# Four layers of graph attention: layer 1's attention bias as contraction rows, and V, half of q and a key product inside the attention

### What is the reference?

```python
def _L0_gnn_ref(x, adjacency, W_q, b_q, W_k, b_k, W_v, b_v, w_g, b_g):
    ...
    scores = jnp.einsum('bihd,bjhd->bhij', Q, K) / jnp.sqrt(jnp.float32(hd))
    a = x @ w_g[:D]
    c = x @ w_g[D:]
    soul_bias = a[:, :, None] + c[:, None, :] + b_g
    scores = scores + (soul_bias + jnp.log(adjacency + EPS))[:, None, :, :]
    attn = jax.nn.softmax(scores, axis=-1)
    out = jnp.einsum('bhij,bjhd->bihd', attn, V).reshape(B, N, D)
    return out + x
...
def _L1_gnn_ref(feats, adj_mat, fc_w, fc_b, q_w, q_b, k_w, k_b):
    ...
    feat_proj = jnp.einsum('bnh,oh->bno', feats, fc_w) + fc_b
    q = jnp.einsum('bnh,oh->bno', feat_proj, q_w) + q_b
    k = jnp.einsum('bnh,oh->bno', feat_proj, k_w) + k_b
    logits = q + jnp.swapaxes(k, 2, 1)
    ...
    return out + feats
```

### What was edited?

The two terms of the outer sum (with b_g) are computed by one product of x with a stationary tile whose first 64 columns hold one half of w_g and whose last 64 the other. Its result is split into high and low parts and copied by four DMAs into rows 96 to 99 of the stacked q and k, opposite rows of a constant, so that the score matmul of layer 1 contracts over 100 rows and yields the biased score. The additions on GpSimd and VectorE, and VectorE's row sums, are gone. Six of eight q and k projections stay ahead of the attention; the second half of q (tiles 4 to 7) is computed in steps 4 and 5, V in steps 0 to 3 and the key product for the second layer in step 10. The adjacency is loaded ahead of the stacks, and x by rows (1 MB) goes behind unit 4.

```diff
+FIRST_PIECES = {0: ("V", 0), 1: ("V", 1), 2: ("V", 2), 3: ("V", 3), 4: ("Q", 0), 5: ("Q", 1), 10: ("kw", 0)}
...
-BY_GROUP = [(0, 0, 0), (0, 1, 0), (0, 1, 1), (0, 0, 1), (1, 0, 0), (1, 1, 0), (1, 0, 1), (1, 1, 1)]
+BY_GROUP = [(0, 0, 0), (0, 1, 0), (0, 1, 1), (1, 1, 0), (1, 0, 0), (1, 1, 1), (0, 0, 1), (1, 0, 1)]
+FIRST_QK = 6
...
+    xT_first = flat[:, 4096:4096 + DC * N].bitcast(F16).rearrange("p (s c n) -> p s c n", s=2, c=DC)
+    late_q = w_down[:, 0].rearrange("p f n -> p (f n)").rearrange("p (s g n) -> p s g n", s=2, g=2)
+    soul = flat[:, 0:N].bitcast(F16).rearrange("p (s n) -> p s n", s=2)
...
+        elif u == 0 and a == 0:
+            sp.wait_ge(soul_in, SOUL_DMAS)
...
+    SOUL_ROWS, SOUL_DMAS = 4, 4 * 16
...
-    def pool_soul_bias(pool, n):
-
-        tile = ring_adj[:, n % 4, :]
-
-        pool.wait_ge(a_ln, n + 1)
-        pool.tensor_tensor(tile, tile, col_row[:, :], ALU.add).then_inc(p_own, 1)
-        pool.wait_ge(p_own, n)
-        pool.tensor_scalar(tile, tile, 1.0, row_add[:, n:n + 1], ALU.mult, ALU.add).then_inc(p_bias, 1)
+    def sp_stack_late_q(sp, g):
+
+        sp.wait_ge(turn_free["dve"], turn.nth[turn.index[0, "Q", g]])
+        for r, part in enumerate(PART_ROWS[0]):
+            sp.dma_start(q_cat[32 * r:32 * r + 32, HG * g:HG * g + HG, HALF:N], late_q[:, part, g, :]
+                         ).then_inc(cat_in[2], 16)
+
+    def pool_soul_rows(pool):
+
+        pool.wait_ge(v_lo, dense.lo_done["soul", 1])
+        for part in range(2):
+            pool.dma_start(k_cat[ROWS + part:ROWS + part + 1, :, :], soul[0:H, part, :]).then_inc(soul_in, 16)
+            pool.dma_start(q_cat[ROWS + 2 + part:ROWS + 3 + part, :, :], soul[P // 2:P // 2 + H, part, :]
+                           ).then_inc(soul_in, 16)
...
-            sp.dma_start(fc_rows[:, :, :], t["fc_rows"]).then_inc(fc_in, 16)
-            sp.dma_start(first_rows, t["rows"][0:FIRST_ROWS].partition_broadcast(P)).then_inc(rows_in, 16)
-            sp.dma_start(x_sb[:, :, :], t["x_rows"]).then_inc(x_in, 16)
+            sp_load_adj(sp, 0)
             sp_stack(sp, 0, 0, 0, (0,))
             sp_stack(sp, 0, 1, 0, (0,))
-            sp_load_adj(sp, 0)
             sp_stack(sp, 0, 1, 0, (1,))
+            sp.dma_start(first_rows, t["rows"][0:FIRST_ROWS].partition_broadcast(P)).then_inc(rows_in, 16)
             sp_load_adj(sp, 1)
             sp_stack(sp, 0, 0, 1, (0,))
             sp_stack(sp, 0, 1, 1, (0, 1))
-            sp_stack_rest(sp, 0)
+            sp.dma_start(fc_rows[:, :, :], t["fc_rows"]).then_inc(fc_in, 16)
             sp_load_adj(sp, 2)
...
+                if u == 4:
+                    for g in range(2):
+                        sp_stack_late_q(sp, g)
+                    sp.dma_start(x_sb[:, :, :], t["x_rows"]).then_inc(x_in, 16)
...
+            pool.memset(q_cat[ROWS:ROWS + SOUL_ROWS, :, :].bitcast(F32), TWO_ONES).then_inc(p_ones, 1)
+            pool.wait_ge(p_ones, 1)
+            pool.memset(k_cat[ROWS:ROWS + SOUL_ROWS, :, :].bitcast(F32), TWO_ONES).then_inc(p_ones, 1)
...
-                if i < NT:
-                    pool_soul_bias(pool, i)
-                    return
...
@@ -905,17 +933,20 @@
                 if u % 8 == 0 and u < 16:
 
                     pe.wait_ge(cat_in[g], 16 * (a + 1) * CAT_DMAS[g])
-                    if u:
-                        pe.wait_ge(cat_in[2], 16 * (a + 1) * CAT_DMAS[2])
+                if u == (8 if a else UNITS // 2):
+                    pe.wait_ge(cat_in[2], 16 * (a + 1) * CAT_DMAS[2])
                 if u == 0:
-
-                    pe.wait_ge(v_lo, dense.lo_done[STACK[a], "qk", 7])
+                    if a == 0:
+                        pe.wait_ge(soul_in, SOUL_DMAS)
+
+                    pe.wait_ge(v_lo, dense.lo_done[STACK[a], "qk", 7 if a else FIRST_QK - 1])
+                rows = ROWS if a else ROWS + SOUL_ROWS
                 if u >= 2:
 
                     pe.wait_ge(v_low, v_low_before[a] + u - 1)
                 for h2 in range(2):
-                    last = pe.matmul(bank_sc[:, 2 * (u % 2) + h2, :], q_cat[0:ROWS, h, tile * P:(tile + 1) * P],
-                                     k_cat[0:ROWS, h, h2 * HALF:(h2 + 1) * HALF], start=True, stop=True)
+                    last = pe.matmul(bank_sc[:, 2 * (u % 2) + h2, :], q_cat[0:rows, h, tile * P:(tile + 1) * P],
+                                     k_cat[0:rows, h, h2 * HALF:(h2 + 1) * HALF], start=True, stop=True)
                 last.then_inc(pe_scores, 1)
 
             def turn_probs(key, src, slot):
@@ -934,8 +965,29 @@
                                  pt_parts[:, group % 2, :, p_part, m, :].rearrange("p (n j) q -> p n j q", n=2)[:, :, 0, :],
                                  start=(m == 0 and term == 0), stop=(m == NT - 1 and term == 2), skip_group_check=True)
 
+            def late_q_product(g):
+
+                key = (0, "Q", g)
+                turn.wait_free(pe, key, turn_free)
+                pe_accumulate(pe, bank_tr[:, turn.bank(key), :], lambda s, c: w_qkv[0][:, 0, s, c, g * P:(g + 1) * P],
+                              lambda s, c: xT_first[:, s, c, HALF:N], DC).then_inc(pe_turn, 1)
+
+            def kw_product():
+
+                key = (0, "kw", 0)
+                pe.wait_ge(fc_in, 16)
+                pe.wait_ge(consts, KW_DONE)
+                turn.wait_free(pe, key, turn_free)
+                out = bank_tr[:, turn.bank(key), :]
+                for ci in range(DC):
+                    for co in range(DC):
+                        last = pe.matmul(out[:, ci * P:(ci + 1) * P], fc_rows[:, co, ci * P:(ci + 1) * P],
+                                         kw_rep[:, co, :], start=(co == 0), stop=(co == DC - 1))
+                last.then_inc(pe_turn, 1)
+
             def attention(a, meanwhile):
-                pe_v(pe, a, 0)
+                if a:
+                    pe_v(pe, a, 0)
                 scores(a, 0)
                 for s in range(LAST_STEP + 1):
                     u = s - LAG
@@ -945,8 +997,18 @@
                         turn_probs((a, "P", u), probs_slot(a, u), u)
                     if s + 1 < UNITS:
                         scores(a, s + 1)
-                    if s + 1 < V_PIECES:
+                    if a and s + 1 < V_PIECES:
                         pe_v(pe, a, s + 1)
+                    if a == 0 and s in FIRST_PIECES:
+                        kind, i = FIRST_PIECES[s]
+                        if kind == "V":
+                            if i == 0:
+                                pe.wait_ge(v_lo_w, 1)
+                            pe_v(pe, 0, i)
+                        elif kind == "Q":
+                            late_q_product(i)
+                        else:
+                            kw_product()
                     group, m = (s - 11) // 8, (s - 11) % 8
 
                     tiles = [(), (0, 1), (), (2, 3), (4, 5), (), (6, 7), ()][m]
...
@@ -1045,26 +1107,22 @@
 
                 for i in pieces:
                     g, m, h = QK[0][i]
-                    pe.wait_ge(first_lo, {(0, 0): 3, (1, 0): 4, (1, 1): 5, (0, 1): 5}[m, h])
+                    pe.wait_ge(first_lo, {(0, 0): 3, (1, 0): 4, (1, 1): 6}[m, h])
                     pe_qk(pe, dense, 0, (i,))
+
+            def soul_product(h):
+
+                pe.wait_ge(consts, WG_DONE)
+                pe_product(pe, dense, ("soul", h), lambda s, c: wide_wg[:, s, c, :],
+                           lambda s, c: xT_first[:, s, c, h * HALF:(h + 1) * HALF])
 
             pe.wait_ge(id_ready, 1)
             keep_warm(10)
-            layer0_qk(range(4))
-            pe.wait_ge(consts, WG_DONE)
-            for i in range(2):
-                pe_product(pe, dense, (0, "c", i), lambda s, c: wide_wg[:, s, c, :],
-                           lambda s, c: xT[:, s, c, i * HALF:(i + 1) * HALF])
-            pe.wait_ge(fc_in, 16)
-            pe.wait_ge(consts, KW_DONE)
-            out = pe_bank(pe, dense, "kw")
-            for ci in range(DC):
-                for co in range(DC):
-                    last = pe.matmul(out[:, ci * P:(ci + 1) * P], fc_rows[:, co, ci * P:(ci + 1) * P], kw_rep[:, co, :],
-                                     start=(co == 0), stop=(co == DC - 1))
-            last.then_inc(pe_dense, 1)
-            layer0_qk(range(4, 8))
-            pe.wait_ge(v_lo_w, 1)
+            layer0_qk((0, 1))
+            soul_product(0)
+            layer0_qk((2,))
+            soul_product(1)
+            layer0_qk((3, 4, 5))
 
 
             attention(0, {HALF_FREE - 1: lambda: layer1_turn_x(0), OUT_TURNED: lambda: k_product(0)})
...
@@ -1253,17 +1311,32 @@
                 first_x(0, slice(c, c + 1), c)
             first_w(0)
             first_w(1)
-            first_x(1, slice(0, DC), DC)
+            act.wait_ge(consts, SBQ_DONE)
+            act_take_qk(act, dense, 0, (0,))
+            for c in range(DC):
+                first_x(1, slice(c, c + 1), DC)
+            act_take_qk(act, dense, 0, (1,))
             first_w(2)
-            act.wait_ge(consts, SBQ_DONE)
```

(177 more changed lines are left out.)

38 lines of the change are left out of this document (23 added, 15 removed).

### What did one profiled run look like?

One profiled execution on the slowest core, in us unless ns is written; L12 is line 12 of the kernel. 1 busy time (PEld: TensorE's weight loads), 2 busy tenths in 40 slices (PEclk: granted clock), 3 DMA queues, 4 the chain that ended last, 5 costly groups with the idle time before them and its releaser, 6 DMA issues.

```text
span 566.3 us, 11675 instructions; the slowest of 8 cores (559.4 to 566.3 us)
## 1 busy us (share of the span) xinstructions
PE 515.9 (91%) x4378; PEld 348.9 (62%) x4378; DVE 468.8 (83%) x901; ACT 426.0 (75%) x733; POOL 318.1 (56%) x223
## 2 busy tenths in 40 slices
PE   6988989998998898989999999889998799999994
PEld 4454656565677685656667666645866566666662
DVE  4699979989759997798989999585248889899977
ACT  4479979997725546699999998585437999999970
POOL 1057879698964404988585814657033457574431
PEclk9999989999998999999999999999999899999998
DMA  8999786657613332966050424500039785644441
GB/s 226 215 186 167 147 121 112 153 98 179 118 56 139 114 110 51 125 101 135 2 113 38 76 77 56 142 10 2 1 56 141 120 152 89 134 75 65 77 68 74
DMA packets 102679, 58.31 MB, mean 103 GB/s; under 512 B 86624, under 2 KB 93536, under 8 KB 102496
## 3 DMA queue, kind: packets, MB, share of 16 engines
q1 hardware_dynamic: 102624, 57.58, 51.3%
HBM read 26.10 MB, written 1.05 MB: 48 GB/s over the span
## 4 chain that ended last, share of the span: by engine, by line
PE 50%; DVE 18%; POOL 9%; ACT 8%; DMA 6%; issue 6%; SPq 2%; POOLq 0%; DVEq 0%; ACTq 0%
PE bank_tr L926 15%; PE bank_sc L502 10%; PE bank_o L973 7%; PE bank_sc L917 7%; DVE probs L1346 6%; PE bank_o L933 4%; ACT probs L1220 3%; POOL w_o_both L791 3%; PE bank_sc L1103 2%; DVE pt L602 2%; DVE pt L1403 2%; PE bank_tr L1012 2%; POOL ring_adj L474 2%; DMA q_cat<-pt 2%; DMA pt<-in_x_cols 1%
## 5 line engine op out<-in xcount | busy, mean ns | idle before, releaser
L1220 ACT ACTIVATE probs<-probs,low_units 128x1024 f32<-128x1024 f32 x168 | 192.4, 1145 | 18.6 <-DVE low_units L1346 13.5
L1346 DVE CUSTOM_DVE_ANT_0 probs<-bank_sc,ring_adj 128x1024 f32<-128x1024 f32 x168 | 203.2, 1216 | 3.4 <-PE bank_sc L917 3.2
L926 PE MATMUL bank_tr<-ident,probs 128*128 128x128 f32 x1248 | 171.9, 279 | 15.2 <-ACT pt L1184 5.5
L926 PEld LDWEIGHTS bank_tr<-ident,probs 128*128 128x128 f32 x1248 | 142.0, 142 | 60.8 <-issue 21.0
L1403 DVE COPY pt<-bank_tr 128x512 f32<-128x512 f32 x152 | 104.5, 688 | 23.6 <-PE bank_tr L926 21.3
L917 PE MATMUL bank_sc<-k_cat,q_cat 96*128 96x512 f16 x384 | 112.6, 382 | 12.0 <-DVE low_units L1346 6.6
L1184 ACT ACTIVATE pt<-bank_tr 128x512 f32<-128x512 f32 x168 | 97.3, 586 | 18.6 <-PE bank_tr L926 17.7
L973 PE MATMUL bank_o<-pt,v_sb 128*32 128x256 f32 x1216 | 101.3, 387 | 0.0
L933 PE MATMUL bank_o<-pt,v_parts 128*32 128x256 f16 x480 | 65.5, 276 | 4.4 <-ACT pt L1184 1.7
L933 PEld LDWEIGHTS bank_o<-pt,v_parts 128*32 128x32 f16 x480 | 41.0, 96 | 35.3 <-issue 29.1
L917 PEld LDWEIGHTS bank_sc<-k_cat,q_cat 96*128 96x128 f16 x384 | 34.1, 98 | 32.3 <-DVE low_units L1346 12.0
(11 more groups left out here) (131 smaller groups left out, 831.2 us busy)
## 6 DMA issues: line engine op xcount, KB each, us to landing
ring_adj<-in_adj SPq DMA_DIRECT2D x32, 512.0 KB, 5.3
q_cat<-pt SPq DMA_DIRECT2D x36, 128.0 KB, 5.0
staged<-in_w_late SPq DMA_DIRECT2D x15, 256.0 KB, 4.2
k_cat<-pt SPq DMA_DIRECT2D x18, 128.0 KB, 3.7
k_cat<-pt SPq DMA_DIRECT2D x9, 256.0 KB, 7.1
x_sb<-in_x_rows SPq DMA_DIRECT2D x1, 1024.0 KB, 12.1
rows<-in_rows SPq DMA_DIRECT2D x1, 896.0 KB, 7.0
pt<-in_w_first SPq DMA_DIRECT2D x3, 256.0 KB, 5.9
```

What stands on the lines that cost most here:

```text
L926: last = pe.transpose(bank_tr[:, turn.bank((*key, i)), q * P:(q + 1) * P], src[:, (4 * i + q) * P:(4 * i + q + 1) * P], ident[:, :])
L1220: act.activation(probs_slot(a, s), probs_slot(a, s), ACT.Exp, scale=-1.0, bias=lift_slot(s) if by_dma(a, s) else low_slot(s), accum_out=su ...
L1346: dve.tensor_tensor_reduce(probs_slot(a, u), bank_sc[:, 2 * (u % 2):2 * (u % 2) + 2, :], ring_adj[:, tile % 4, :], -1.0, BIG, ALU.add, ALU ...
```

### How long did it take before?

| | before |
|---|---|
| median of 3 runs | 610.77 us (567.79, 610.77, 734.95) |
| profiled execution's own time | 568.15 us |
| its span (slowest core) | 566.3 us |
| spans of the cores | 559.4 to 566.3 us |
| granted clock of the cores | 0.985 to 0.994 |
| PE / PEld / DVE busy | 515.9 / 348.9 / 468.8 us |
| ACT / POOL busy | 426.0 / 318.1 us |
| L474 and L476, POOL, one tile's bias | 2.375 and 1.125 us, seven times each |
| the first score matmuls | 27.81 us |

### What did the forecast say?

TensorE's chain was taken to bound the start, VectorE the first attention steps, TensorE and VectorE the relieved attention. From 568.15 us, about 1 us net at the start plus 5 from GpSimd gave 562, range 553 to 570.

### Faster or slower?

The kernel now needs 0.75% more time.

| | before | after |
|---|---|---|
| median | 568.45 us (5 runs, 567.79 to 734.95) | 571.81 us (5 runs, 571.53 to 583.45) |
| ratio | | 1.0075, 95% interval 1.0053 to 1.0098 |
| profiled execution's spans, eight cores | 559.4 to 566.3 us, median 562.65 | 565.3 to 569.6 us, median 567.7 |
| first score matmul, median core | 26.7 us | 29.6 us |
| PE / DVE / ACT / POOL busy | 515.9 / 468.8 / 426.0 / 318.1 us | 517.7 / 466.2 / 425.8 / 303.6 us |

What follows compares the result with a forecast made beforehand.

Steps and rivals of the forecast that it cites:

- the projections end earlier: Ahead of layer 1's attention: dense work ends near 21 us instead of 26.17; start gains 6.5 us with other removals.
- the bias rows: Ahead of layer 1's first score: four row copies and the stacked copies may land last, 1 us lost.
- the moved work: Inside layer 1's attention, 28 to 50 us: late q splits, key split, preparation and V copy cost about 4.5 us.
- GpSimd's relief: Layer 1's attention: GpSimd loses 24.5 us of work, units go from 1.92 to 1.83 us, 5 us over some 54.
- The other side: Bias rows and adjacency delay first score past 28 us, moved work costs 3.5, TensorE still bounds attention: 571 us.

### Why was the prediction wrong?

The prediction said 562 us from 568.15: 5.5 us won net ahead of the first score, 4.5 us of moved work paid inside the attention, 5 us returned by GpSimd. Measured were 571.81 us. The main cause is the wait for the four bias rows: with them left out and everything else of the change in place the kernel took 566.24 us, ratio 0.998 against the kernel before, where the change as it stands has 1.0075. A low clock behind that wait and a second wait beside it take the rest of what had been promised. Below, a unit is one of the 64 pairs of head and query tile of layer 1's attention, and it starts with VectorE's instruction on its scores.

**Right in size, a little late: the projections end earlier.** They were said to end near 21 us; they ended at 22.0 on the slowest core, where it was 26.2 before. With the bias rows left out unit 0 started at 23.3 us in the median of the cores, 5.4 us earlier than the 28.7 before, where 6.5 had been forecast, the cost of the rows not counted.

**Wrong: the bias rows were put at 1 us.** This is the step that failed. They leave GpSimd at 20 to 22 us and the last landed at 30.8 on the slowest core; TensorE stood 8.8 us for it, and 6.8 to 10.4 on the others. With the rows left out the median core's first score came at 22.7 us instead of 29.6. So the rows cost 6.9 us there, which ate the 4 us that the shorter projections had won and 2.9 more. At the last unit 5.4 us of it were left (144.6 us against 150.0). The chain shows it:

```profile
21.73 9.01 DMA q_cat<-pt
30.75 0.09 issue
30.84 1.86 PE bank_sc L948 x4
```

The four copies carry 16 KB each, and the size is not what makes them slow: with the row broadcast, the second adjacency tile and the second group's stacks moved out of their way the same copies landed in 3.1 us instead of 5.8 and 7.5 on one core (2.5 to 4.1 instead of 4.9 to 8.4 over all cores), and the first score came at 23.9 us. The Trainium skill, page "DMA: Bandwidth & Descriptors", section "Anatomy of one DMA — SWDGE (gpsimd) path", fits a DMA issued from GpSimd as 2.0 us plus its bytes at 436 GB/s. By that fit one of these would take 2.04 us, an estimate; 3.1 lies 1.1 us above it, 5.8 and 7.5 at about three times and more. Before the change the DMA engines were already full in that stretch (DMA share 0.98, the number before the last), which was in the profile and was not priced. Slowest core before, us, PE, PEld, DVE, ACT, POOL, granted clock, DMA share, GB/s:

```profile
20.00:31.00 11.00, 9.80 (x61) 5.71 (x59) 9.24 (x25) 5.53 (x7) 1.42 (x1) 1.00 0.98 196
```

**Not foreseen: the clock.** The prediction had no term for it. Before, TensorE went from the projections to the scores with 0.3 us of pause and a granted clock of 1.00 on the slowest core. After, it stood 8.8 us, the granted clock of 20 to 31 us was 0.72, and the first four score records took 1.86 us instead of 1.02. In the clock records of that core it goes from 1.00 to 0.5 at 24.8 us and back at 35.0 us, the levels of 2.4 and 1.2 GHz. With TensorE kept busy through the wait the clock stayed at 1.00 there, and the first 16 units took 31.2 us on all eight cores, where those of the changed kernel took 31.7 to 33.3. So the clock is 0.5 to 2.1 us of the loss, 1.2 on the median core.

**Right: the moved work costs nearly its length.** It was put at 4.5 us, because VectorE was busy 21.86 of 22 us there. Without the low clock the first 16 units took 31.2 us against 26.9 before, 4.3 more. VectorE's busy time in them rose by 3.6 us (26.2 to 29.8); the rest is waiting, 1.1 us in units 4 to 8, where each part of q goes from TensorE through ScalarE to VectorE, and less in units 8 to 16 than before. With q's second half projected ahead again, 1.3 to 2.2 us went from units 4 to 8, and nothing was lost ahead, since all engines stood waiting there.

**Too large for the time as a whole: GpSimd's relief at 5 us.** It was read from the pace of the slowest core beside that of the last attention. For that one core it was right: its units 16 to 63 took 91.3 us before, and the changed kernel's cores take 86.3 to 86.6. But the median core had 88.8 before, so it gained only 2.5. With GpSimd's two bias instructions alone cut short in the kernel before, units 16 to 63 took 86.2 us on every core and the time fell by 3.6 us, ratio 0.9935.

**The sum.** At unit 0 the median core is 1.9 us later where 5.5 earlier was forecast; the first 16 units take 5.5 more, 4.3 of them moved work and 1.2 the clock; GpSimd returns 2.5 instead of 5. That is 1.9 + 5.5 - 2.5 = 4.9 us, and 5.05 was measured in the median of the cores' spans (562.65 to 567.7). The time is that of the slowest core, and the profiled execution before had one at 566.3, 3.6 above its median, while after it was 569.6, only 1.9 above. So the time rose by 3.3 to 3.7. The cores lie closer together because GpSimd's bias instructions had held them up unequally: the 64 units took 114.3 to 119.0 us before, and 113.1 on every core with those instructions cut short.

**The other side was named, but not as the likeliest.** The prediction gave 571 us for the case that bias rows and adjacency delay the first score past 28 us; it came at 29.6 and the time at 571.8. Its range ended at 570. That the number came so near is partly luck: that case had 3.5 us of moved work and no relief, and measured were 5.5 us with the clock and a relief of 2.5 to 3.6. What spoke for it was in the trace: copies that start when the DMA engines are full, in front of every score.

**A second wait stood behind.** Without the bias rows the kernel took 566.24 us, 5.6 us less than with them, where 6 to 9 less had been expected. ScalarE stood 5.4 to 8.3 us for the second adjacency tile, whose logarithm comes ahead of the first exponential, and units 4 to 8 took 12.9 us against 6.5 before. In the changed kernel the same tile lands about when the rows do. With that tile and the other bulk copies out of the way the first score came at 23.9 us, units 4 to 8 took 10.4, and the cores at full clock spanned 561.4 to 563.2 us: level with the kernel before (559.4 to 566.3), and not below it. Whoever removes the first wait meets this one, and behind both the moved work is still to be paid.

### What carries over to other kernels?

A small copy that releases the first instruction of a long stage is on the path with its landing time under load (here 5.8 and 7.5 us, and 3.1 without the load), not with its size: look up what else the DMA engines carry in that interval, and issue the small copy ahead of bulk loads or hold those back. Work moved out of a stage that then waits for a transfer saves nothing there and costs its full length in the stage that is bound. The relief of a busy engine is to be read unit by unit and on every core: here the slowest core would give 5.0 us, the median one 2.5, and the time fell by 3.6.

### What did the runs show of the hardware that was not expected?

In one set of runs the changed kernel took 571.81 us, on another chip 581.55. There the kernel before had no core low in 17 runs, the changed kernel two to six cores in all six. On the low ones the granted clock was 0.81 from 35 to 37 us on until 197 to 199 us, so through nearly all of layer 1, with TensorE busy 90.0 of 90 us from 60 to 150 on one of them. They spanned 575.8 to 580.7 us where most of the others took 563 to 570. On every low core that was profiled, here and with the edits, the 0.81 is one stretch of 160 to 162 us. Low cores came in pairs (0 and 1, 2 and 3, 4 and 5, 6 and 7), often one pair of a die alone, sometimes both.

The Trainium skill, page "TensorE: Matmul & The Clock Gate", section "Seeing it yourself", tells of a peak-current limit that takes a whole die to 13/16 of 2.4 GHz. The 0.81 of these rows agrees with that figure; the pairs do not agree with a whole die, and the measurement decides.

What TensorE does ahead of the first score has a part in it. With 0.3 to 0.8 us of pause there (the kernel before) a core was low in 1 of 30 runs on two chips. With 1.7 to 2.2 us (bias rows left out) it was none of ten. With the pause at 2.7 to 9.6 us (rows issued by SyncE, bulk copies held back, second half of q ahead again, and the unedited change on the other chip) it was all 21 runs on the same two chips, but only one of five in the first set of runs of the change, with a pause of 6.8 to 10.4 us. With TensorE kept busy through the long wait it was none of four, and through the shorter wait with the bulk copies held back five of ten, on two cores of the profiled run from 13.4 us on, ahead of any pause. What sets the low clock off is open.
